# Norm statistics without VectorE's waits on itself, a third buffer for rounded parts, and a last turn ended in three sets

## The edit

A new constant makes the buffers of `hi` and `lo` three, and all waits on stored parts count by it. In `aggregate`, the last aggregate raises `var_ready` itself; VectorE no longer waits for it and signals with a no-op. In `factors_of`, the shift (minus mean times reciprocal) moves into `shifts_of`; for all pieces but the first it is issued behind the tile's sum of squares, and the wait on `norm_ready` behind it is gone. In the last turn `end_turn` replaces `end_pair`: tiles 0 and 1, tile 2, and tile 3 are three sets whose steps are interleaved. The additions of the first two sets are GpSimd's, that of the last stays on VectorE, and there are three stores.

```diff
+NPARTBUF = 3
...
-    hi = low("hi", [P, 2, 4, QW], F32R)
-    lo = low("lo", [P, 2, 4, QW], F32R)
+    hi = low("hi", [P, NPARTBUF, 4, QW], F32R)
+    lo = low("lo", [P, NPARTBUF, 4, QW], F32R)
...
-        wait(act, parts_out[it % 2], it // 2 * 64)
+        wait(act, parts_out[it % NPARTBUF], it // NPARTBUF * 64)
...
+        def stats_before(n, i0):
+            return (2 * TG - 1) * n - (n > 0) + (1 if i0 else 0)
         def aggregate(n, i0=0, i1=TG):
-            wait_apart(dve, passed, stat_step, 2 * n * TG + i0 + i1)
+            wait_apart(dve, passed, stat_step, stats_before(n, i0) + i1 - i0)
             for i in range(i0, i1):
-                nc.vector.bn_aggr(g_mv[:, i, :], g_stats[:, i, :]).then_inc(stat_step, 1)
-            wait_apart(dve, passed, stat_step, 2 * n * TG + 2 * i1)
-            dve.nop().then_inc(var_ready, 1)
-
-        def factors_of(n, i0, i1, count):
+                ins = nc.vector.bn_aggr(g_mv[:, i, :], g_stats[:, i, :])
+                ins.then_inc(*((stat_step, 1) if i < i1 - 1 else (var_ready, 1)))
+        def factors_of(n, i0, i1, count, shift=True):
             dve.wait_ge(std_ready, count)
             nc.vector.reciprocal(norm[:, n, 0, i0:i1], g_std[:, i0:i1]).then_inc(rstd_ready, 1)
+            if shift:
+                shifts_of(n, i0, i1, count)
+        def shifts_of(n, i0, i1, count):
             wait_apart(dve, passed, rstd_ready, count)
             nc.vector.scalar_tensor_tensor(out=norm[:, n, 1, i0:i1], in0=g_mv[:, i0:i1, 0], scalar=-1.0,
                                            in1=norm[:, n, 0, i0:i1], op0=ALU.mult,
                                            op1=ALU.mult).then_inc(norm_ready, 1)
-            wait_apart(dve, passed, norm_ready, count)
 
         def factors(n):
-            factors_of(n, 0, TG, n + 2)
+            factors_of(n, 0, TG, n + 2, shift=False)
...
+            for k, at_ in [(1, 1), (2, 3)] + [(i + 2, i * TG + 3) for i in range(1, NPIECE - 2)]:
+                if n == at_:
+                    shifts_of(k, 0, TG, k + 2)
...
+        ENDS = (slice(0, 2), slice(2, 3), slice(3, 4))
...
-                    for b in range(2):
-                        pair = slice(2 * b, 2 * b + 2)
-                        sp.wait_ge(ob_ready, NG + b)
-                        sp.dma_start(ov[NG - 1, :, pair], ob[:, pair]).then_inc(out_done, 16)
-                    sp.wait_ge(out_done, (NG + 2) * 16)
+                    for b, tiles in enumerate(ENDS):
+                        sp.wait_ge(*((ob_ready, NG + b) if b < len(ENDS) - 1 else (last_ready, 1)))
+                        sp.dma_start(ov[NG - 1, :, tiles], ob[:, tiles]).then_inc(out_done, 16)
...
-                by_inputs(pool, lambda exact: None, meet, unbounded.gpsimd)
+                def program(exact):
+                    pool.wait_ge(out_done, NG * 16)
+                    for b, tiles in enumerate(ENDS[:-1]):
+                        pool.wait_ge(step_f, at(NG - 1, LN_STEPS, LN_STEPS_TO[b]))
+                        pool.tensor_tensor(ob[:, tiles], y[:, tiles], x2[:, (NG - 1) % 2, tiles], ALU.add).then_inc(ob_ready, 1)
+                by_inputs(pool, program, meet, unbounded.gpsimd)
...
+                def end_turn(step, put_y):
+                    def done(count):
+                        wait_apart(dve, passed, step_f, at(NG - 1, LN_STEPS, count))
+                    def put(tiles):
+                        for j in range(tiles.start, tiles.stop):
+                            put_y(j)
+                    def statistics(tiles):
+                        wait_apart(dve, passed, y_ready, at(NG - 1, TG, TG + tiles.stop))
+                        for j in range(tiles.start, tiles.stop):
+                            step.add(nc.vector.bn_stats(g.st[:, 2, j], y[:, j]))
+                        return step.n
+                    def aggregates(tiles, count):
+                        done(count)
+                        for j in range(tiles.start, tiles.stop):
+                            step.add(nc.vector.bn_aggr(g.mv[:, 2, j], g.st[:, 2, j]))
+                        return step.n
+                    def variances(tiles, count):
+                        done(count)
+                        nc.vector.tensor_scalar(g.mv[:, 2, tiles, 1], g.mv[:, 2, tiles, 1], LN_EPS, None,
+                                                ALU.add).then_inc(var_f, 1)
+                    def inverses(b):
+                        dve.wait_ge(std_f, NG + b)
+                        step.add(nc.vector.reciprocal(g.rs[:, 2, ENDS[b]], g.sd[:, 2, ENDS[b]]))
+                        return step.n
+                    def scales(b, count):
+                        done(count)
+                        for j in range(ENDS[b].start, ENDS[b].stop):
+                            step.add(nc.vector.tensor_scalar(y[:, j], y[:, j], g.mv[:, 2, j, 0:1], g.rs[:, 2, j:j + 1],
+                                                             ALU.subtract, ALU.mult))
+                        return step.n
+                    two, third, fourth = ENDS
+                    put(two)
+                    variances(two, aggregates(two, statistics(two)))
+                    put(third)
+                    s_third = statistics(third)
+                    r_two = inverses(0)
+                    a_third = aggregates(third, s_third)
+                    assert scales(0, r_two) == LN_STEPS_TO[0]
+                    variances(third, a_third)
+                    put(fourth)
+                    s_fourth = statistics(fourth)
+                    r_third = inverses(1)
+                    a_fourth = aggregates(fourth, s_fourth)
+                    assert scales(1, r_third) == LN_STEPS_TO[1]
+                    variances(fourth, a_fourth)
+                    done(scales(2, inverses(2)))
                     dve.wait_ge(out_done, NG * 16)
-                    nc.vector.tensor_tensor(ob[:, j0:j1], y[:, j0:j1], x2[:, (NG - 1) % 2, j0:j1],
-                                            ALU.add).then_inc(ob_ready, 1)
+                    nc.vector.tensor_tensor(ob[:, fourth], y[:, fourth], x2[:, (NG - 1) % 2, fourth],
+                                            ALU.add).then_inc(last_ready, 1)
...
+                            end_turn(step, put_y)
```

More of the change, by code:

```diff
@@ L379, in prep @@
     lo_ready = sem("lo_ready")
-    parts_out = [sem(f"parts_out{i}") for i in range(2)]
+    parts_out = [sem(f"parts_out{i}") for i in range(NPARTBUF)]
     v_out = [sem(f"v_out{i}") for i in range(2)]
@@ L421, in store_parts @@
                         :, :, piece_of(it) * QW:(piece_of(it) + 1) * QW]
-                    sp.dma_start(dst, buf[:, it % 2, 2 * qk:2 * qk + 2, :].bitcast(F32)).then_inc(parts_out[it % 2], 16)
+                    sp.dma_start(dst, buf[:, it % NPARTBUF, 2 * qk:2 * qk + 2, :].bitcast(F32)).then_inc(parts_out[it % NPARTBUF], 16)
         def load(it):
-            sp.wait_ge(parts_out[it % 2], (it // 2 + 1) * 64)
+            sp.wait_ge(parts_out[it % NPARTBUF], (it // NPARTBUF + 1) * 64)
             sp.wait_ge(v_out[it % 2], (it // 2 + 1) * 16)
@@ L435, in sync @@
                 load(it - NQT + 1)
+        for i in range(NPARTBUF):
+            sp.wait_ge(parts_out[i], len(range(i, NPIECE, NPARTBUF)) * 64)
         for i in range(2):
-            sp.wait_ge(parts_out[i], NPIECE // 2 * 64)
             sp.wait_ge(v_out[i], NPIECE // 2 * 16)
@@ L465, in put_hi @@
         act.wait_ge(tq_ready, n + 1)
-        wait(act, parts_out[it % 2], it // 2 * 64)
-        nc.scalar.copy(hi[:, it % 2, :, j * P:(j + 1) * P], p_tq[s]).then_inc(hi_ready, 1)
+        wait(act, parts_out[it % NPARTBUF], it // NPARTBUF * 64)
+        nc.scalar.copy(hi[:, it % NPARTBUF, :, j * P:(j + 1) * P], p_tq[s]).then_inc(hi_ready, 1)
     def scalar(act):
@@ L584, in put_lo @@
             dve.wait_ge(hi_ready, n + 1)
-            wait(dve, parts_out[it % 2], it // 2 * 64)
-            nc.vector.tensor_tensor(lo[:, it % 2, :, j * P:(j + 1) * P], p_tq[s],
-                                    hi[:, it % 2, :, j * P:(j + 1) * P].bitcast(F32),
+            wait(dve, parts_out[it % NPARTBUF], it // NPARTBUF * 64)
+            nc.vector.tensor_tensor(lo[:, it % NPARTBUF, :, j * P:(j + 1) * P], p_tq[s],
+                                    hi[:, it % NPARTBUF, :, j * P:(j + 1) * P].bitcast(F32),
                                     ALU.subtract).then_inc(lo_ready, 1)
@@ L630, in vector @@
             dve.wait_ge(tq_ready, n + 1)
-            dve.wait_ge(parts_out[it % 2], it // 2 * 64)
-            nc.vector.tensor_copy(hi[:, it % 2, :, j * P:(j + 1) * P], p_tq[s]).then_inc(hi_ready, 1)
+            dve.wait_ge(parts_out[it % NPARTBUF], it // NPARTBUF * 64)
+            nc.vector.tensor_copy(hi[:, it % NPARTBUF, :, j * P:(j + 1) * P], p_tq[s]).then_inc(hi_ready, 1)
             put_lo(n)
@@ L1262, in round_weights @@
                                     apply_absolute_value=True).then_inc(w_step, 1)
-        for s in range(2):
-            dve.wait_ge(g.parts_out[s], NPIECE // 2 * 64)
```

(26 more changed lines are left out.)

## What the kernel has to compute

```python
x = x + layernorm(attn(layernorm(x)))     # x: 2 x 2048 x 256, 16 heads of 16
x = x + layernorm(ffn(layernorm(x)))

def attn(x):                              # causal
    q, k, v = heads(x @ Wq), heads(x @ Wk), heads(x @ Wv)
    q, k = rope(rmsnorm(q, q_norm_w)), rope(rmsnorm(k, k_norm_w))
    return merge(softmax(q @ k.T / sqrt(16) + causal) @ v) @ Wo

def ffn(x):                               # hidden size 1024
    h = silu(x @ w1.T * s1) * (x @ w2.T * s2)
    h = gelu(h @ h1.T * t1)
    h = gelu(h @ h2.T * t2)
    return h @ w3.T * s3
```

## Where the time went without the edit

| | |
|---|---|
| median of three runs | 1310.12 us (1309.19 to 1311.15) |
| profiled execution | 1311.17 us, span 1309.4 us |
| granted TensorE clock, mean | 0.991 |
| busy: PE, PEld, DVE, ACT, POOL | 98%, 62%, 58%, 57%, 14% |
| chain that ended last: PE, DVE, issue, DMA | 89%, 5%, 2%, 2% |
| its costliest lines | PE L1629 49%, L1191 18%, L1168 13%, L667 4% |

### One profiled run, no edit

The page is one execution under the profiler, slowest core; times in us unless marked ns, Lnnn a source line. Parts: engine busy times, 40 slices in busy tenths (PEclk is TensorE's granted clock), DMA queues, the critical chain, the costliest instruction groups (busy, mean ns, idle before and its releaser), DMA issues.

```text
span 1309.4 us, 23314 instructions
## 1 busy us (share of the span) xinstructions
PE 1289.6 (98%) x7532; PEld 816.1 (62%) x7532; DVE 760.5 (58%) x1459; ACT 746.1 (57%) x987; POOL 187.5 (14%) x336
## 2 busy tenths in 40 slices
PE   8998999999999999999999999999999999999996
PEld 6665333333333333333788888888888888888885
DVE  6997174737373744345863846728557375483733
ACT  5777999999999999999322212213232122221311
POOL 4676030303121211122000000000000000000000
PEclk9998999999999999999999999999999999999998
DMA  5679744444454444330120100201102001020000
GB/s 190 230 252 262 221 122 133 122 121 133 112 141 134 119 122 126 93 101 5 44 55 1 52 14 5 59 0 48 16 0 64 0 32 32 0 60 4 17 1 18
DMA packets 96405, 106.81 MB, mean 82 GB/s; under 512 B 43584, under 2 KB 57792, under 8 KB 94912
## 3 DMA queue, kind: packets, MB, share of 16 engines
q1 hardware_dynamic: 95744, 105.59, 28.7%
q10 hardware_dynamic: 576, 0.15, 0.0%
HBM read 68.45 MB, written 33.55 MB: 78 GB/s over the span
## 4 chain that ended last, share of the span: by engine, by line
PE 89%; DVE 5%; issue 2%; DMA 2%; SPq 1%; ACT 1%; DVEq 0%; ACTq 0%
PE psum L1629 49%; PE psum L1191 18%; PE psum L1168 13%; PE psum L667 4%; PE psum L1326 2%; PE psum L672 2%; DVE den L1245 2%; PE psum L648 1%; DMA qk_parts<-lo 1%; SPq L727 1%; DVE staged L1258 1%; DMA KT<-qk_parts 1%; PE psum L640 1%; DVE Wr L1256 0%; DMA X<-x 0%
## 5 line engine op out<-in xcount | busy, mean ns | idle before, releaser
L1150 ACT ACTIVATE probs<-psum 128x1024 f32<-128x1024 f32 x544 | 499.6, 1279 | 4.1 <-PE psum L1168 3.9
L1191 PE MATMUL psum<-probs,V 128*32 128x512 f32 (+3 forms) x2560 | 305.4, 541 | 0.0
L1168 PEld LDWEIGHTS psum<-QT,KT 64*128 64x128 f32 x1280 | 108.5, 185 | 237.9 <-ACT probs L1150 190.6
L1707 ACT ACTIVATE temp<-psum,S_scales 128x512 f32<-128x512 f32 x128 | 86.6, 688 | 269.9 <-PE psum L1629 250.9
L1629 PE MATMUL psum<-ha_s,Wr 128*128 128x512 f32 x1024 | 235.1, 391 | 0.0
L1168 PE MATMUL psum<-QT,KT 64*128 64x512 f32 (+3 forms) x1280 | 230.4, 434 | 4.5 <-ACTq L1143 2.1
L1629 PE MATMUL psum<-hb_s,Wr 128*128 128x512 f32 x1024 | 233.4, 389 | 0.0
L1629 PEld LDWEIGHTS psum<-ha_s,Wr 128*128 128x128 f32 x1024 | 192.2, 188 | 40.1
L1629 PEld LDWEIGHTS psum<-hb_s,Wr 128*128 128x128 f32 x1024 | 192.2, 188 | 39.9
L1120 POOL TENSOR_SCALAR_AFFINE_SELECT probs<-probs 128x256 f32<-128x256 f32 x256 | 105.7, 434 | 368.4 <-ACT probs L1150 360.6
L1727 DVE CAST ha_s<-temp 128x512 fp32r<-128x512 f32 x128 | 54.6, 427 | 145.6 <-ACT temp L1707 143.4
(11 more groups left out here) (103 smaller groups left out, 887.9 us busy)
## 6 DMA issues: line engine op xcount, KB each, us to landing
KT<-qk_parts SPq DMA_DIRECT2D x256, 64.0 KB, 2.9
QT<-qk_parts SPq DMA_DIRECT2D x256, 64.0 KB, 2.5
staged<-wffn SPq DMA_DIRECT2D x11, 1024.0 KB, 5.5
v_all<-vst SPq DMA_DIRECT2D x8, 1024.0 KB, 5.3
qk_parts<-hi SPq DMA_DIRECT2D x16, 512.0 KB, 5.0
qk_parts<-lo SPq DMA_DIRECT2D x16, 512.0 KB, 6.0
V<-v_all SPq DMA_DIRECT2D x32, 256.0 KB, 3.2
x_in<-x SPq DMA_DIRECT2D x9, 512.0 KB, 3.9
```

The costliest lines, as they stand in the source:

```text
L1150: nc.scalar.activation(probs[turn_of(u, i, NPB)][:, 0:n], p_s[turn_of(u, i, NSB)][:, 0:n], ACT.Exp).then_inc(probs_ready, 1)
L1168: ins = pe.matmul(p_s[turn_of(u, i, NSB)][:, n * QW + c:n * QW + c + w], KT[rows, h // 2, kb * P:(kb + 1) * P], QT[rows, h // 2, qt * QW + ...
L1191: ins = pe.matmul(p_o[order % 2][h * STRIP:(h + 1) * STRIP, q0:q0 + w], V[:, kb, h, :], probs[turn_of(u, i, NPB)][:, n * QW + c:n * QW + c ...
L1707: nc.scalar.activation(dst, bank[n % NBK][:], ACT.Gelu, scale=S[:, layer, m:m + 1]).then_inc(h23_ready, 1)
```

## On the chip

The kernel needs nearly the same time, 0.26% less.

The change takes the kernel from 1310.18 to 1306.74 us (medians of 8 runs each), a ratio of 0.9974 with a 95% interval of 0.9965 to 0.9984: 3.4 us faster, between 2.1 and 4.6 us. The profiled executions differ by 3.6 us (1309.4 and 1305.8 us of span).

The account below looks back on a forecast made before the run. TensorE was taken to pace the projection where VectorE's statistics waits let it. Attention about 3.3 us earlier plus 1.1 us in the last turn made 4.4 us, so 1305.9 us, 8 in 10 between 1303.7 and 1308.3.

Parts of the forecast that it names:

- without those waits VectorE's four tiles fit under TensorE's: Projection stage, 42.29 to 102.77 us: eighteen tiles at 3.24 instead of 3.36 us each, up to 2.2 us gained.
- 0.6 us at the start: First tiles of the projection, where the chain runs through the same statistics waits: another 0.6 us estimated.
- the 1.1 us: Projection from 42.29 to 72.54 us: excess of nine tiles over 3.24 us each, won when the fourth piece was stored.
- 1.7 were forecast: Fourth piece's store, near 75 us: earlier by 0.6 us from the start plus 1.1 us from nine tiles.
- the wait for the V buffer stays and moves with SyncE's queue: Last piece's copy of V waits until 110.73 us; with still two V buffers it moves only by the fourth store's gain.
- 1.57 us for the third buffer "in full": ScalarE's later wait, on the path to the first exponential: the third buffer removes all 1.57 us.
- everything behind it is relative to that start: After the start of attention: attention starts about 3.3 us earlier, and everything behind it is relative to that.
- 1.1 us for the last turn: Last turn: with three interleaved sets the fourth tile goes alone through copy, statistics, scaling and addition; 1.1 us less.
- The feared other side: SyncE's queue delays the second unit's loads and GpSimd's additions hold up the last store: 1311 us; slower given 0.04.

## Review

### Why the prediction was right in its total and wrong in most of its terms

The forecast was 1305.9 us, faster; measured were 1306.74 us, a ratio of 0.9974 (0.9965 to 0.9984) to the kernel before. The direction and the two places of the gain, the projection stage with the start of attention and the last turn, were right. The sum came out within 1 us (4.4 us forecast, 3.4 measured) because misses on either side cancelled, and that is luck.

**Main cause.** There are two separate gains. The lighter statistics, with the third buffer behind them, let attention start earlier: its first exponential stood at 120.38 instead of 122.89 us, and 1.54 of these 2.51 us reached the last turn. The three interleaved sets shorten VectorE's part of the last turn from 8.96 to 7.59 us. With the statistics alone the kernel took 1308.54 us (0.9983, 0.9973 to 0.9992), with the three sets alone 1307.95 us (0.9980, 0.9971 to 0.9990), with the third buffer alone 1310.20 us (0.9998, 0.9989 to 1.0008). By their ratios the first two bring 2.2 and 2.6 us, together 4.8, while the whole change brought 3.4 (2.1 to 4.6); the intervals allow that they add up, but don't show it. No timed run shows a gain by the third buffer.

**Wrong: "without those waits VectorE's four tiles fit under TensorE's".** The prediction took up to 2.2 us from a tile pace falling from 3.36 to 3.24 us. It fell to 3.32. The shift of the norm (minus mean times reciprocal), an operation on four columns, was moved behind the sum of squares, where GpSimd is at work on its product; there it takes 0.86 us instead of 0.34 and ends with GpSimd's instruction (52.51 and 52.50 us). VectorE's four tiles so take 13.30 us, more than TensorE's 12.95. With the shift issued between the two rotation products, while GpSimd is idle, it took 0.15 us, the pace was 3.24 us, and the kernel 1304.72 us (0.9957, 0.9940 to 0.9974). The Trainium skill, page "SBUF — State Buffer", section "SBUF: two separate sides", says that the second pair of SBUF ports is shared by VectorE and GpSimd as "an exclusive lock, not a bandwidth split": between a VectorE operation with two SBUF inputs and a GpSimd operation that reads SBUF, the one that starts first keeps the ports for its whole instruction and the other waits. The trace agrees: GpSimd's instruction and the shift each read two SBUF tensors, GpSimd's had started first (51.44 and 51.65 us), and 0.86 us against 0.15 us is the price of the wait.

**Wrong, the other way: 0.6 us at the start.** The first tiles gained more. By the tile that started at 25.94 us the profiled execution of the change was 1.96 us ahead. Of these, 0.32 us are an earlier start of that execution (its second tile stood at 15.04 instead of 15.36 us; in the other executions with the lighter statistics it stood between 15.10 and 15.48). Another 0.78 us are TensorE's clock, which was at 0.50 from 21 to 24 us in the profiled execution before: with the third buffer alone, the statistics unchanged and the clock at 1.00, the tile started at 25.16 us. The rest, about 0.9 us, is the statistics: VectorE's sum of squares of the second tile no longer stands behind the shift and the waits (17.79 instead of 19.05 us). At 40.74 us, once VectorE's own pace ruled and the clock's share was made good, 1.39 us were left, or 1.07 without the earlier start, where 0.6 were forecast. The pace from there on brought 0.21 of the 1.1 us (up to the tile that started at 72.38 us before and at 70.78 after). So the fourth piece's store came 1.58 us earlier, 1.26 of it by the change, where 1.7 were forecast.

**Right: the wait for the V buffer stays and moves with SyncE's queue.** It ended at 109.03 instead of 110.73 us, 1.70 us earlier, and grew from 1.51 to 1.98 us, as ScalarE came to it earlier than the queue did. It isn't there in every execution: with the third buffer alone, and the same two V buffers, the copy didn't wait, as the store that frees the buffer had been issued 1.52 us earlier.

**Wrong size: 1.57 us for the third buffer "in full".** The wait is gone, but behind it ScalarE now waits 0.88 us for TensorE's last projection. The way from the V copy to the first exponential shrank by 0.81 us. The 1.57 us were also a matter of the one execution: with only the last turn changed, the same wait was 0.52 us and the exponential came 1.08 us earlier than before. With the third buffer alone it came 0.89 us earlier, though neither buffer was waited for in that execution, so that number doesn't show what the buffer is worth.

**Open by one pair of profiles, right in the mean: "everything behind it is relative to that start".** Of the 2.51 us, 0.70 were lost before the first inversion of softmax denominators (157.23 us after, 159.04 before) and 0.27 behind it. The earlier start isn't what cost them. With only the last turn changed, the way from the first exponential to that inversion was 36.92 us, as long as after the change (36.85) and longer than before (36.15), though its code up to there is that of the kernel before. The mean of these two executions with the old projection stage lies 2.15 us behind the mean of two with the new one (the change, and the change with the two last tiles stored together) at the first exponential, 1.85 us behind it at the inversion and 1.86 us at the last turn's first copy. So most of the earlier start arrives.

What differs from execution to execution is TensorE's clock: ahead of attention TensorE has gaps, and then its granted clock falls to 0.50 (1.2 GHz instead of 2.4), in most executions for about ten microseconds. It fell 0.3 us behind the first exponential before and 1.8 us after the change, but 2.0 us behind it with only the last turn changed; the later it falls, the more of the half clock lies on TensorE's full work. When TensorE was kept busy through the gaps, the clock stayed at 1.00 and the inversion started at 154.82 us from the same first exponential. The Trainium skill, page "TensorE: Matmul & The Clock Gate", section "What's actually happening", says that the window in which the chip watches TensorE's activity runs freely and isn't reset by the start of a kernel. It fits that, without showing it, that behind the same gap of 2.0 us in the first tiles the clock fell in the kernel before (at 21 us) and not with the third buffer alone, whose code does the same there. In the timed runs the kernel with the repeated products held the clock (0.997 or 0.998 in the mean, against 0.994 to 0.996), but at 0.9972 it wasn't distinguishable from the change (0.9974), so the price of the half clock in an average run stays open.

**Too small: 1.1 us for the last turn.** VectorE's part gained 1.37 us: its last set shrank from 4.44 to 3.23 us, and it starts 0.16 us sooner behind the first copy (4.36 instead of 4.52 us). The profiled execution gained another 0.69 us behind the last addition (5.33 instead of 6.02 us). That the smaller last store brings it isn't shown: with the two last tiles stored together the tail was 5.85 us, with the small store it was between 5.2 and 6.0 us in four executions, and with the old end between 5.7 and 6.3 in three.

**The feared other side did not come.** GpSimd's additions end at 1298.59 and 1299.65 us, ahead of VectorE's last one at 1300.47; the second unit's first inversion is 1.77 us earlier, as the first unit's is 1.81, so SyncE's loads didn't delay it.

### What to carry to other kernels

Before a small VectorE operation is moved out of one wait, look at what GpSimd does at the new place: with two inputs in SBUF it stood still here until GpSimd's instruction ended, and the profile shows that as a long duration (0.86 instead of 0.15 us), not as a wait. A wait that is taken away is worth only the distance to the next one; here 0.8 of 1.57 us, as TensorE's own pace lay right below it. A gain of a microsecond is not read from one profile of each kernel: two executions with the same code up to the last turn differed by 1.08 us in the start of attention, as one waited 1.57 us for its stores where the other waited 0.52. Look at the granted clock of every execution, and at the same landmark in several.

### What the runs showed of the hardware

- A VectorE operation on 128x4 elements with two SBUF inputs took 0.15 us with GpSimd idle, and 0.34 and 0.86 us when it fell into GpSimd's instructions of 1.27 and 1.06 us, each time ending with them.
- At the start of attention TensorE's granted clock fell to 0.50 and stayed there for 10.2 us in six executions and for 6.8 us in one, while TensorE was busy for most of the time; repeating a few products ahead of it kept it at 1.00 without moving the first exponential (120.34 and 120.38 us).
- Behind a gap of 2.0 us in TensorE's work, at 20.6 us, the clock fell to 0.50, until 24 to 25 us, in two executions and stayed at 1.00 in a third with the same code up to there.
- The same tail behind the last addition (store, landing, end) varied from 5.2 to 6.3 us between executions, as much as some of the terms that were to be measured.
